# A four-layer graph network: the first layer's destination part as three bf16 parts instead of one f32 tile

## What was changed

`here` is kept as three bf16 tiles: the high part of the f32 value, the high part of the rest, and what is left. `spread` is bf16. The expansion of a tile is three bf16 products that accumulate. One function, `node_rows`, builds the rows for both steps and splits them; before the first step the three parts are stored in DRAM and loaded with three transfers, ahead of the second step they are written in place. `table` goes.

```diff
-    spread = k.sb("spread", [P, NQ, QUAD * P], F32, own)
+    spread = k.sb("spread", [P, NQ, QUAD * P], BF16, own)
...
-            for to, of in loads[:1]:
+            for to, of in loads[:PARTS]:
                 eng.dma_start(to, of).then_inc(s_here, 16)
...
-                    last = eng.matmul(hid[:, j, :], spread[:, q, t * P:(t + 1) * P], here[:, bass.ds(cols[t] * 2, W2)],
-                                      start=True, stop=True)
+                    for m in range(PARTS):
+                        last = eng.matmul(hid[:, j, :], spread[:, q, t * P:(t + 1) * P], here[:, m, bass.ds(cols[t] * 2, W2)],
+                                          start=m == 0, stop=m == PARTS - 1)
                 last.then_inc(s_exp, 1)
...
-                eng.wait_ge(s_here, 16)
+                eng.wait_ge(s_here, 16 * PARTS)
...
+def node_rows(k, own, here=None):
...
+        @block.scalar
+        def _(eng):
+            for w in range(NW + 1):
+                if w < NW:
                     eng.wait_ge(s_mm, w + 1)
+                    stored(eng, w)
+                    eng.activation(src_st[:, w // G % 2, w % G, :], k.ps[:, w % MEAN, 0:HALF], ACT.Copy).then_inc(s_src, 1)
+                if w:
+                    eng.wait_ge(s_dst, w)
+                    eng.activation(part(w - 1, 0), row[:, (w - 1) % 3, :], ACT.Copy).then_inc(s_high, 1)
+                    eng.wait_ge(s_rest, w)
+                    eng.activation(part(w - 1, 1), row[:, (w - 1) % 3, :], ACT.Copy).then_inc(s_mid, 1)
+
+        @block.vector
+        def _(eng):
+            for w in range(NW + 1):
+                if w < NW:
                     eng.wait_ge(s_src, w + 1)
+                    stored(eng, w)
+                    if w >= 3:
+                        eng.wait_ge(s_part, w - 2)
+                    eng.tensor_tensor(row[:, w % 3, :], k.ps[:, w % MEAN, HALF:2 * HALF], f.bias1[:, :], ALU.add).then_inc(s_dst, 1)
+                if w:
+                    r = row[:, (w - 1) % 3, :]
+                    eng.wait_ge(s_high, w)
+                    eng.tensor_tensor(r, r, part(w - 1, 0), ALU.subtract).then_inc(s_rest, 1)
+                    eng.wait_ge(s_mid, w)
+                    eng.tensor_tensor(part(w - 1, 2), r, part(w - 1, 1), ALU.subtract).then_inc(s_part, 1)
...
-        here = k.sb("here", [P, NW, 2 * D], F32, own)
+        here = k.sb("here", [P, PARTS, NW, 2 * D], BF16, own)
         rows = k.rows0
-        again = [(here[:, :, :], k.here0.rearrange("(w p) d -> p w d", p=P)),
+        again = [(here[:, j, :, :], k.here0[j].rearrange("(w p) d -> p w d", p=P)) for j in range(PARTS)]
```

More of the change, by code:

```diff
@@ L24 @@
 T4, T16 = 4, 16
+PARTS = 3
 BANK = 512
@@ L1607, in evacuate @@
         eng.activation(cols[:, c0:c0 + n], k.ps[:, b, 0:n], ACT.Copy).then_inc(s_done, 1)
[L1610 to L1679, removed]
@@ L1852, in _ @@
                     refill(q, q)
-            for to, of in loads[1:]:
+            for to, of in loads[PARTS:]:
                 eng.dma_start(to, of).then_inc(s_back, 16)
@@ L1859, in _ @@
                 eng.wait_ge(s_locs[q], 16 * (bodies + 1))
-            eng.wait_ge(s_back, 16 * len(loads[1:])) if loads else None
+            eng.wait_ge(s_back, 16 * len(loads[PARTS:])) if loads else None
         @block.gpsimd
@@ L2036, in first_weights @@
             (f.w_att[:, :], a[L + "att_W2"].partition_broadcast(P)), (f.b_att[:, :], wide("att_b2"))]
-def first_rows(k):
+def node_rows(k, own, here=None):
     nc = k.nc
     f = k.first
[L2045 to L2067, removed]
@@ new lines, in node_rows @@
+    G, HALF, MEAN = 5, 2 * D, 7
+    early = here is None
+    mean_wide, mean = k.sb("mean_wide", [P, P], F32, own), k.sb("mean", [P, 1], F32, own)
+    src_st = k.sb("src_rows", [P, 2, G, HALF], F32, own)
+    row = k.sb("dst_row", [P, 3, HALF], F32, own)
+    parts = k.sb("dst_parts", [P, 2, PARTS, G, HALF], BF16, own) if early else here
+    names = ("s_dve", "s_mean", "s_g", "s_mm", "s_row", "s_keep", "s_high", "s_rest", "s_mid", "s_part", "s_h")
+    s_dve, s_mean, s_g, s_mm, s_src, s_dst, s_high, s_rest, s_mid, s_part, s_h = (k.sem(x) for x in names)
@@ new lines, in node_rows, with stored @@
+    s_st = [k.sem(f"s_st{j}") for j in range(2)]
+    stores = 1 + PARTS if early else 1
+    of = lambda rows, g: rows[g * G * P:(g + 1) * G * P, :].rearrange("(w p) d -> p w d", p=P)
+    part = lambda w, j: parts[:, w // G % 2, j, w % G, :] if early else parts[:, j, w, :]
+    def stored(eng, w):
+        if w // G >= 2:
+            eng.wait_ge(s_st[w // G % 2], 16 * stores * (w // G // 2))
+    with nc.Block() as block:
+        @block.tensor
+        def _(eng):
+            for w in range(NW):
+                if w >= MEAN:
+                    eng.wait_ge(s_dst, w - MEAN + 1)
+                eng.matmul(k.ps[:, w % MEAN, :], k.hT[:, w * P:(w + 1) * P], f.w1[:, :], start=True, stop=True).then_inc(s_mm, 1)
+            if early:
@@ L2068, in _ @@
                 eng.wait_ge(s_mean, 1)
                 eng.matmul(k.ps[:, MEAN, 0:D], mean_wide[:, :], f.wg[:, :], start=True, stop=True).then_inc(s_g, 1)
[L2071 to L2074, removed]
+        @block.scalar
+        def _(eng):
+            for w in range(NW + 1):
+                if w < NW:
                     eng.wait_ge(s_mm, w + 1)
-                    if g >= 2:
-                        eng.wait_ge(s_st[g % 2], 32 * (g // 2))
-                    eng.activation(src_st[:, g % 2, w % G, :], k.ps[:, w % MEAN, 0:HALF], ACT.Copy).then_inc(s_src, 1)
@@ L2080, in _ @@
[L2080 to L2083, removed]
-                    eng.wait_ge(s_src, w + 1)
-                    if g >= 2:
-                        eng.wait_ge(s_st[g % 2], 32 * (g // 2))
-                    eng.tensor_tensor(dst_st[:, g % 2, w % G, :], k.ps[:, w % MEAN, HALF:2 * HALF], f.bias1[:, :], ALU.add).then_inc(s_dst, 1)
+                    stored(eng, w)
+                    eng.activation(src_st[:, w // G % 2, w % G, :], k.ps[:, w % MEAN, 0:HALF], ACT.Copy).then_inc(s_src, 1)
@@ new lines, in _ @@
+                if w:
[4 more added lines that the diff above has]
+        @block.vector
+        def _(eng):
+            for w in range(NW + 1):
+                if w < NW:
+                    eng.wait_ge(s_src, w + 1)
+                    stored(eng, w)
[8 more added lines that the diff above has]
+                    eng.tensor_tensor(part(w - 1, 2), r, part(w - 1, 1), ALU.subtract).then_inc(s_part, 1)
+            if early:
@@ L2094, in _, with first_rows @@
                 eng.wait_ge(s_g, 1)
[L2095 to L2099, removed]
-                eng.dma_start(k.h0, k.h[:, :, :].rearrange("p w d -> p (w d)")).then_inc(s_h, 16)
[L2101 to L2107, removed]
-                eng.wait_ge(s_h, 16)
-        k.end_phase()
+                c.step(eng.tensor_tensor(f.glob[:, :], k.ps[:, MEAN, 0:D], f.bg[:, :], ALU.add))
+                c.step(eng.scalar_tensor_tensor(f.glob[:, :], f.glob[:, :], 0.0, f.c2[:, :], ALU.max, ALU.add))
+        @block.sync
+        def _(eng):
+            if early:
+                eng.dma_start(k.h0, k.h[:, :, :].rearrange("p w d -> p (w d)")).then_inc(s_h, 16)
+            for g in range(NW // G):
+                eng.wait_ge(s_src, (g + 1) * G)
+                eng.dma_start(of(k.rows0, g), src_st[:, g % 2, :, :]).then_inc(s_st[g % 2], 16)
+                if early:
+                    eng.wait_ge(s_part, (g + 1) * G)
+                    for j in range(PARTS):
+                        eng.dma_start(of(k.here0[j], g), parts[:, g % 2, j, :, :]).then_inc(s_st[g % 2], 16)
+            for j in range(2):
+                eng.wait_ge(s_st[j], 16 * stores * len(range(j, NW // G, 2)))
+            if early:
+                eng.wait_ge(s_h, 16)
+            eng.wait_ge(s_part, NW)
+    k.end_phase()
+def first_rows(k):
+    nc = k.nc
+    k.rows0 = nc.dram_tensor("rows0", [NP, 2 * D], F32, kind="Internal").ap()
+    k.here0 = nc.dram_tensor("here0", [PARTS, NP, 2 * D], BF16, kind="Internal").ap()
+    k.h0 = nc.dram_tensor("h0", [P, NW * D], F32, kind="Internal").ap()
+    k.early = nc.dram_tensor("early_rows", [EARLY * QUAD, P, 2 * D], F32, kind="Internal").ap()
+    with ExitStack() as own:
+        node_rows(k, own)
 def layer0(k, a):
@@ L2118, in layer0 @@
     with own:
-        here = k.sb("here", [P, NW, 2 * D], F32, own)
+        here = k.sb("here", [P, PARTS, NW, 2 * D], BF16, own)
         rows = k.rows0
-        again = [(here[:, :, :], k.here0.rearrange("(w p) d -> p w d", p=P)),
-                 (k.h[:, :, :].rearrange("p w d -> p (w d)"), k.h0), (k.x[:, :, :], a["x"])]
+        again = [(here[:, j, :, :], k.here0[j].rearrange("(w p) d -> p w d", p=P)) for j in range(PARTS)]
+        again += [(k.h[:, :, :].rearrange("p w d -> p (w d)"), k.h0), (k.x[:, :, :], a["x"])]
         for step in range(2):
@@ L2125, in layer0 @@
                 with ExitStack() as inner:
```

(5 more changed lines are left out.)

## The program it belongs to

```python
h = x
for _ in range(2):
    edge_feat = jnp.concatenate([h[src], h[dst]], axis=-1)
    messages = _mlp2(edge_feat, msg_W1, msg_b1, msg_W2, msg_b2)
    att = jax.nn.sigmoid(_mlp2(edge_feat, att_W1, att_b1, att_W2, att_b2))
    weighted = messages * att
    aggregated = jax.ops.segment_sum(weighted, dst, num_segments=num_nodes)
    combined = jnp.concatenate([h, aggregated], axis=-1)
    h = _mlp2(combined, upd_W1, upd_b1, upd_W2, upd_b2) + h + global_repr
```

## Baseline

| what | value |
|---|---|
| median of three runs | 6799.79 us |
| the profiled execution's own time | 6790.17 us |
| its span in the profile | 6788.4 us |
| TensorE busy (matmul / weight load) | 74% / 50% |
| VectorE, ScalarE, GpSimd busy | 46%, 25%, 37% |
| mean granted TensorE clock | 0.872 |
| first step, first gather to about 2100 us | from 1070.1 us |
| second step, last gather | 3248.8 us |
| granted clock, 1400 to 1600 us (first step) | 0.99 |
| granted clock, 2400 to 2600 us (second step) | 0.99 |

### One profiled run, no edit

How to read it: one execution, slowest core, us unless ns; L and a number is a source line. 1 busy time by engine, 2 the same in 40 slices (tenths; PEclk the granted TensorE clock), 3 DMA queues, 4 the chain that set the end, 5 groups by cost and what they waited for, 6 DMA issues and landing times. The chain is left out here.

```text
span 6788.4 us, 96497 instructions
## 1 busy us (share of the span) xinstructions
PE 5016.0 (74%) x29088; PEld 3405.5 (50%) x29089; DVE 3103.6 (46%) x7293; ACT 1689.4 (25%) x4273; POOL 2500.6 (37%) x2524
## 2 busy tenths in 40 slices
PE   3555776777777777777798999999999987333343
PEld 2334555666665666666444444444444444333333
DVE  5887995666665666666564212112111123111111
ACT  3006994444443333333202001001011012000000
POOL 0753003555552777777100000000000002777776
PEclk7568998999999999999899999999999998555555
DMA  3439996444443444444483553553544524111112
GB/s 118 153 108 311 330 327 206 129 130 129 129 130 89 130 129 130 126 121 124 155 304 124 193 193 133 193 194 133 192 164 161 193 82 171 50 50 50 50 50 55
DMA packets 460201, 1007.84 MB, mean 148 GB/s; under 512 B 66081, under 2 KB 309718, under 8 KB 449494
## 3 DMA queue, kind: packets, MB, share of 16 engines
q1 hardware_dynamic: 348454, 711.13, 31.3%
q0 software_dynamic: 111536, 293.76, 15.6%
HBM read 768.42 MB, written 236.21 MB: 148 GB/s over the span
## 5 line engine op out<-in xcount | busy, mean ns | idle before, releaser
L1872 POOL DMA_INDIRECT ring<-rows,stage x1428 | 1396.5, 978 | 1251.8 <-issue 692.8
L1728 POOL DMA_INDIRECT ring<-rows,stage x808 | 808.2, 1000 | 2713.1 <-ACT stage L1712 2467.3
L1375 PE MATMUL ps<-strip,trans_part 128*128 128x512 f16 (+1 forms) x8232 | 1606.3, 356 | 23.2 <-DVE trans_part L1292 23.2
L1946 PE MATMUL ps<-here,spread 128*128 x3264 | 943.7, 413 | 521.0 <-DVE spread L1883 320.0
L1375 PEld LDWEIGHTS ps<-strip,trans_part 128*128 128x128 bf16 x8232 | 756.4, 98 | 928.1 <-issue 77.3
L1946 PEld LDWEIGHTS ps<-here,spread 128*128 128x128 f32 x3264 | 566.8, 193 | 636.9 <-issue 590.9
L1779 PE MATMUL ps<-ring,mark 128*128 128x128 f32 x1616 | 414.7, 438 | 628.3 <-DMA ring<-rows,stage 626.6
L1904 DVE TENSOR_TENSOR ring<-ring,ps 128x512 f32<-128x512 f32 x816 | 560.7, 687 | 664.7 <-PE ps L1946 591.1
L1779 PEld LDWEIGHTS ps<-ring,mark 128*128 128x128 f32 x1616 | 357.1, 326 | 685.9 <-issue 685.9
L1964 PE MATMUL ps<-ring,mark 128*128 128x128 f32 x3264 | 689.4, 299 | 0.0
L1284 DVE TENSOR_TENSOR trans<-ps,be 128x512 f32<-128x512 f32 x96 | 66.4, 692 | 1186.5 <-PE ps L1365 1186.5
(11 more groups left out here) (340 smaller groups left out, 5384.5 us busy)
## 6 DMA issues: line engine op xcount, KB each, us to landing
strip<-adj SPq DMA_DIRECT2D x392, 800.0 KB, 4.3
adj<-piece SPq DMA_DIRECT2D x120, 640.0 KB, 4.6
locs<-loc_rows SPq DMA_DIRECT2D x420, 128.0 KB, 3.1
ahead<-ahead_piece SPq DMA_DIRECT2D x125, 320.0 KB, 4.7
back<-back_piece SPq DMA_DIRECT2D x125, 320.0 KB, 4.6
sheet<-ahead SPq DMA_DIRECT2D x25, 1600.0 KB, 8.4
sheet<-back SPq DMA_DIRECT2D x25, 1600.0 KB, 7.0
ring<-rows,stage POOLq DMA_INDIRECT x2236, 2.5
```

The lines of the kernel that those rows point to most:

```text
L1375: last = eng.matmul(k.ps[:, b, 0:cols], part[:, (step * NW + w) % TABLES, m, t * D:(t + 1) * D], strip[:, at % RING, c0:c0 + cols], start= ...
L1728: eng.indirect_dma_start(ring[:, t, :], None, rows, bass.IndirectOffsetOnAxis(stage[:, t:t + 1], 0)).then_inc(s_full[q], 16)
L1872: eng.indirect_dma_start(ring[:, t, :], None, rows, bass.IndirectOffsetOnAxis(stage[:, t:t + 1], 0)).then_inc(s_full[q], 16)
L1946: last = eng.matmul(hid[:, j, :], spread[:, q, t * P:(t + 1) * P], here[:, bass.ds(cols[t] * 2, W2)], start=True, stop=True)
```

## Timing with the edit

The kernel now needs 3.0% more time.

The changed kernel takes 6997.77 us (median of 8 runs, 6991.81 to 7005.12) where the kernel before takes 6796.89 us (8 runs, 6770.08 to 6811.99). The ratio is 1.0299, with a 95% interval of 1.0279 to 1.0318: 3.0% slower, 201 us. The profiled execution has a span of 6999.4 us and a mean granted clock of 0.805, where it was 0.872.

The account below looks back on a forecast made before the run. It took TensorE and VectorE alternating on one PSUM bank to bound the first step and saturated GpSimd gathers the second; 130 to 150 + 5 - 54, some 95 us net, gave 6705 us, with 6640 to 6775 holding 8 times in 10.

Parts of the forecast that it names:

- The loop runs over TensorE and VectorE, and VectorE's one-hot ends the wait before the next expansion: First layer, first step: TensorE and VectorE take turns on one PSUM bank, 4.97 us per group, with a 0.48 us one-hot.
- An expansion falls from 1.13 to 0.93 us: First step's loop: six bf16 products of 256 columns replace four f32 passes, 0.20 us less, twice per group.
- A one-hot falls to about 0.25 us: First step's loop, VectorE: the one-hot becomes bf16 from bf16, 512 columns in about 0.25 us, 0.23 less.
- So a group loses 0.63 us and the first step 129 us or more: First step: 0.63 us saved per group over 204 groups, 129 us, up to 180 if products follow faster.
- The second step is held at 5.08 us by the gathers and gains 5 us: Second step: GpSimd issues four gathers per group at 1.27 us each, is saturated, and limits the gain to about 5 us.
- The two builds cost 23 us each, the load 8 us: Node-row builds: 25 windows at 0.9 us more, 23 us, twice; loading three parts delays the first step about 8 us.
- The way to end slower: the granted clock drops in the second step, to 6980 us: PE idles more, lower clock for a third of both passes, 136 groups at +2 us; slower by over 0.5%: 0.07.

## Review

### Why the prediction was wrong

The main cause: TensorE's sequencer was already what ended a group, and the change gave it more to do. A tile's expansion went from one product with one address to three, each with a register operation of 46 to 51 ns of its own, at 124 ns from product to product. The sequencer then reached the second of the group's two register loads (0.59 us each) 0.5 us later, and the array waited for it, 1.54 us at the end of a group where it had waited 1.00 to 1.05. With one of the two register loads taken out of the changed kernel it took 6760.53 us, 237 us less. With the address of the expansions made constant as well (every tile then reads the first window's rows, so the choice of the window is left out) it took 6600.51 us, another 160 us less with the same products. A lower clock took a part too, and the new way of building the rows a smaller one.

Point by point:

- *The loop runs over TensorE and VectorE, and VectorE's one-hot ends the wait before the next expansion.* This is the step that failed; the work of TensorE's sequencer stood nowhere in it. It was taken from the release that the profile infers ("<-DVE spread"): the one-hot was the last thing seen to end before the expansion. In the code the expansion reads a one-hot made a whole group earlier. With one register load taken out of the kernel before, the first step's group fell from 5.07 to 4.34 us and the whole ratio was 0.9837, with VectorE's work as it was; had the one-hot ended the wait, nothing would have changed. An idle array with an idle releaser asks for a look at the queue's own instructions, which filled the 1.0 us of idle time here.
- *An expansion falls from 1.13 to 0.93 us.* Right: 0.92 us. But the 0.20 us was no gain, since the sequencer had no slack to follow; in a group at the full clock first to second expansion gained 0.2 us, second to next lost 0.5 us.
- *A one-hot falls to about 0.25 us.* It took 0.35 us, and off the path.
- *So a group loses 0.63 us and the first step 129 us or more.* It became longer, by 0.47 us a group and 95.6 us in the step. With a filler product that kept the clock at the full level it was 0.18 us shorter again; the other 0.29 us is the sequencer, and at the full clock alone the median group went from 4.94 to 5.25 us. With a single register load in both kernels the change still lengthened it, from 4.25 to 4.56 us.
- *The second step is held at 5.08 us by the gathers and gains 5 us.* The limit is there, but only downwards: the group rose to 5.56 us, above it, and the step lost 70.0 us. The 5 us had no working either: over the whole step a group took 5.21 us before, and a floor of 5.08 us would have left 27 us. A limit by another engine doesn't protect against a longer chain.
- *The two builds cost 23 us each, the load 8 us.* About right in sum: a stage behind the first build began 17.4 us later (541.4 and 558.8 us), the time from the first gather to the first expansion, in which the parts are loaded, grew by 11.6 us (from 14.9 to 26.5), and the stretch between the steps, with the second build, by 16.2 us. A window takes 1.57 us instead of the 1.8 us reckoned. In all 48 us of the 211 us are these.
- *The way to end slower: the granted clock drops in the second step, to 6980 us.* The time is close to that by luck. The clock did drop, in both steps, from about 0.98 to 0.77, but a group wholly at the lower level took 5.80 us against 5.25, 0.55 us more and not 2, and with a filler product (one more f32 product of zeros per group, in the array's idle time) that brought the clock back to 0.99 or more in both steps only 75 of the 201 us went away. The filler also costs dispatches, so the clock's part may be a few microseconds more. That the drop comes from longer waits and shorter products in a group is argued, not shown.

The pieces, for the 211 us between the profiled executions: builds and load 48 us, clock 0.18 us x 406 distances = 73 us, sequencer (0.29 + 0.16) us x 203 = 91 us, the end -2 us; that makes 210. The split between clock and sequencer rests on the filler run.

Products at a constant address followed one another at 109 to 110 ns. That spacing agrees with the Trainium skill, "TensorE: Matmul & The Clock Gate", section "Wait — 56ns, not 53.3ns?": a product of N columns follows the last after N / 2.4 GHz plus about 2.5 ns, by which an estimate for 256 columns is 109 ns. The length of a register load, 586 to 593 ns in the traces, agrees with the Trainium skill, "DMA: Bandwidth & Descriptors", section "Latency and other measured facts", which puts the floor of a `tensor_load` at about 600 ns.

### What to carry to other kernels

Where a product's address comes from a register, splitting one product into three costs three address operations on the queue in place of one, each between two products; count them against the array time saved, and compute the address once or arrange the data so that one address serves. When TensorE is idle and the named releaser had no reason to hold it, read the queue's own rows (register loads above all) before believing the releaser: taking out one of two loads of 0.59 us per group was worth 1.6% of the kernel before. A distance that stays the same from group to group tells the real releaser: here the next expansion came 0.59 to 0.63 us behind the second register load in eight groups of ten. When a run takes something out, count in its trace what went with it: with the address constant, a register load of each group was gone too. And look at the granted clock of the stretch after such a change: here it fell from 0.98 to 0.77, and that came on top.

### What the runs showed of the hardware that was not expected

The share of time that TensorE is busy doesn't tell its clock. In the kernel before with one register load, with f32 expansions, it was busy 142 of 200 us in the second step at a granted clock of 1.00; in the changed kernel at a constant address, with bf16 expansions, 158 of 200 us at 0.78:

```profile
2700.00:2900.00 200.00, 141.89 (x891) 128.40 (x891) 130.14 (x446) 66.65 (x225) 154.62 (x150) 1.00 0.44 122
```

```profile
2700.00:2900.00 200.00, 157.83 (x1066) 141.58 (x1066) 126.46 (x460) 65.84 (x228) 152.78 (x156) 0.78 0.47 127
```

Part of the 158 us is the low clock itself, since products last longer at it. The two runs differ in more than the type of their expansions, and which difference kept the clock up was not tried.

And a saturated GpSimd isn't a fixed limit. Its gathers, 2600 to 2800 us, in the kernel before and in the same kernel with one register load:

```profile
L1872 POOL DMA_INDIRECT ring<-rows,stage x158 | 152.4, 965 | 48.1 <-issue 48.1
```

```profile
L1884 POOL DMA_INDIRECT ring<-rows,stage x150 | 156.1, 1041 | 45.7 <-issue 45.7
```

Each gather takes 1.04 instead of 0.97 us there, and the group of the second step 5.42 instead of 5.21 us, though TensorE had become quicker. It took back about 43 us (0.21 us x 203) of what the single load gave in the first step. The mean hides two kinds of gather. From the kernel before with one register load:

```profile
2601.78 0.95 POOL L1884 DMA_INDIRECT ring<-rows,stage  x1 [0.30 <-issue]
...
2602.90 0.67 DVE L1906 SCALAR_TENSOR_TENSOR mark<-tile_no,by_dst 128x512 f32<-128x512 f32 x1
...
2603.03 1.36 POOL L1884 DMA_INDIRECT ring<-rows,stage  x1 [0.30 <-issue]
...
2604.69 0.94 POOL L1884 DMA_INDIRECT ring<-rows,stage  x1 [0.30 <-issue]
```

In its second step 184 of 813 gathers began 0.1 to 0.5 us behind the start of a `mark` one-hot on VectorE, nearly one in every group of four gathers, and took 1.36 us on average; the 629 others took 0.95 us. In the kernel before 60 gathers of that step fell so, with 1.35 us on average. In the two steps of all six traces no gather that no `mark` overlapped took more than 1.07 us. So the pace of the single load put a `mark` just ahead of a gather in almost every group. No run moved the `mark`, so that it is what lengthens the gather is argued from this coincidence and not shown.
